# Score banks and ring slots shared out anew: two double maxima in flight, the query product two groups ahead

## The chip, the cores and the metric

One core of one Trainium2 chip runs the whole program. The metric is device time in microseconds, the median of three runs. The engines are TensorE (PE, its weight loads PEld), VectorE (DVE), ScalarE (ACT), GpSimd (POOL) and SyncE (SP), which only issues transfers.

## What is computed

Four images of 4096 tokens, 64 wide, in three stages, all in float32:

```python
# 1. tokens: a 3x3 convolution whose nine weights per pixel are computed from the pixel
y = relu(batchnorm(conv1x1(x)));  w = conv2_w @ y + conv2_b
h = sum over the nine taps of shifted(x) * w
# 2. attention, one head, on layernorm(h)
scores = (q @ k.T) / 8;  prob = softmax(scores), rows with q[0] or k[0] of zero masked
h = h + (prob @ v) @ Wo.T + bo
# 3. eight experts with a capacity, the first choice of softmax(layernorm(h) @ gate_w)
h = h + expert(layernorm(h)) * probability, tokens over the capacity dropped
```

## The kernel before

**Stages.** A start computes the first image's tokens, layer norm, transposed tokens `xT`, and what its first group of queries needs. Then a stream of 32 groups (four images, eight groups of 512 queries each) does the attention, with everything else of the images laid into it; an end and a loop over pairs of experts follow. Every engine has its program written out by hand, and the engines meet only at semaphores.

**A group and its 16 steps** (`group`, one for each engine). A step takes 256 keys. TensorE writes the scores of 256 keys by 512 queries into two banks of PSUM: three pairs of products (lines 755, 757, 763; high part of the keys with high part of the queries, low with high, high with low). The pair of line 763 brings the negative row maximum in as well (`q2`), so it waits for that in step 0. ScalarE takes the exponential of both banks (line 934, into `p32`). TensorE multiplies it with the values three steps later (`weigh`, line 677, into `ps_o`). The scores have four banks, `ps_s`, two for each of two steps: before step n, TensorE waits for the exponential of step n-2 (line 752).

**The ring.** The row maxima of group t+1 are made while group t runs, from 16 double entries "A": TensorE multiplies 128 queries by 1024 keys into both banks of `ps_a` (`a_products`, line 589), VectorE reduces them to two maxima per query (`reduce_a`, line 1145). The same two banks take the other entries of the ring: a tap "t" (`tap_product`, line 595; VectorE multiplies it with the shifted image, lines 1130 and 1138; POOL adds it to `h`, line 504), gate logits "l" (lines 605 and 1195), a count "c". A single entry takes one bank, a double entry both. A product waits until the bank's last user has been read (`ring_free`, line 578). The lists `RING` say at which step of which kind of group the entries stand; the first entry of a step, if it is an "A", comes right behind the scores (`early`), the others behind the value products and the bank work (`late`).

**The bank ps_m.** One more bank serves many small products in turn; `BANK` says at which step. "q" is the query product of the next group (`u_product`, line 572; ScalarE copies its high part into `q1`, line 895; VectorE subtracts for the low part, line 1160). "conv" is the small convolution of the next image (line 618; ScalarE line 873; VectorE `low_y`, lines 1111 and 1113). "post" projects the last group's result (line 685), after which VectorE adds it to `h` (`residual`, lines 1177 to 1182); "T" and "X" are transpositions (line 631), "mask" a test of rows (line 623). At the end of a group `max_rows` (line 638) spreads the row maxima over the columns. TensorE waits before each use until the last content of the bank has been read (`m_read`).

**VectorE's order in a step** is: the early entry, then what belongs to the bank work of the step before, then the layer norms and the routing of `between`, then the late entries.

**Kinds of group.** In each image: the first is "logits" (gate and routing of the image before; "plain" in the first image), four with "taps" of the next image ("plain" in the last), then "norm", "root" (square roots of both layer norms; the first transpositions of the next image) and "keys" (the other transpositions; "last" at the very end).

Of the kernel before, what the change touches and what calls it, by code (L numbers as in the profile page):

```python
# [61 lines left out]
def tower(nc, x, conv1_w, conv1_b, bn_gamma, bn_beta, bn_mean, bn_var, conv2_w, conv2_b,  # L62
# [31 lines left out]
    PLAIN = ["", "", "A", "AA", "A", "A", "A", "A", "AA", "A", "A", "AA", "A", "A", "A", "", ""]  # L94
    RING = {
        "plain": PLAIN, "last": [""] * 17,
        "norm": ["", "", "", "A", "A", "AA", "A", "AA", "A", "AA", "", "AA", "A", "A", "AA", "", ""],
        "root": ["", "", "A", "A", "AA", "A", "A", "AA", "AA", "", "AA", "", "A", "A", "AA", "", ""],
        "taps": ["", "", "A", "A", "At", "At", "At", "A", "AtA", "At", "AtA", "At", "AtA", "At", "A", "", ""],
        "keys": PLAIN,  # L100
        "logits": ["", "", "Al", "Al", "Al", "AA", "Al", "AAl", "Al", "AA", "AA", "Al", "AAl", "", "", "", "c"],
# [6 lines left out]
        "taps": {0: "q", 1: "conv", 6: "post"},  # L108
        "root": {0: "q", 5: "post", 12: "T0", 13: "T1", 14: "T2", 15: "T3"},
        "keys": {0: "q", 1: "T4", 2: "T5", 3: "T6", 4: "T7", 6: "post", 9: "mask"},  # L110
        "logits": {0: "q", 1: "X0", 2: "X1", 3: "X2", 4: "post", 5: "X3", 6: "X4", 7: "X5", 10: "X6", 11: "X7"},
    }
    BANK["norm"] = BANK["plain"]
    R32 = 4
# [5 lines left out]
    with ExitStack() as ctx:  # L120
# [13 lines left out]
        ps_s = psum("ps_s", [P, 4, 512])  # L134
        ps_a = psum("ps_a", [P, 2, 512])
# [51 lines left out]
        q1 = sb("q1", [P, 2, GQ], F32R)  # L187
        q2 = sb("q2", [P, 2, GQ], F32R)
        qlo = sb("qlo", [P, GQ])
# [120 lines left out]
        def places_of(entries_so_far):  # L310

            return len(entries_so_far) + entries_so_far.count("A")

        TAP_ENTRIES = PCH * TAPS
        START = TAP_ENTRIES + QT * KC
        count = {kind: places_of("".join(RING[kind])) for kind in RING}
        assert count["plain"] == count["norm"] == count["root"] == count["keys"] == QT * KC
        assert count["taps"] == QT * KC + TAPS and count["logits"] == QT * KC + KC + 1
# [31 lines left out]
        def bank_at(kind, j, first, more):  # L350

            what = BANK[kind].get(j)
            if what == "post" and first or what and what[0] == "T" and not more:
                return None
            return what

# [107 lines left out]
        def _(pool):  # L464
# [41 lines left out]
            def start():  # L506
                for i in range(PCH):
                    for kk in range(1, TAPS):
                        add_tap(0, i, 0, i * TAPS + kk, kk)
                pool.wait_ge(zero_out, 16 * FILLS)  # L510
# [43 lines left out]
        def _(pe):  # L554
# [20 lines left out]
            def ring_free(base, p):  # L575
                if p >= 2:

                    pe.wait_ge(a_used, base + p - 1)
# [3 lines left out]
            def a_products(base, p, t, a):  # L582
# [3 lines left out]
                for half in range(2):  # L586
                    ring_free(base, p + half)
                for half, rows in enumerate(HALVES):
                    pe.matmul(ps_a[:, (p + half) % 2, :], q1[rows, t % 2, qt * P:(qt + 1) * P],  # L589
                              xT[rows, x, 0, c * 512:(c + 1) * 512], start=True, stop=True).then_inc(a_full, 1)  # L590

            def tap_product(base, p, par, k):
                ring_free(base, p)
                for part in range(2):
                    mm = pe.matmul(ps_a[:, p % 2, :], tapw[:, part, CENTER_FIRST[k], :, :], y[:, par, :],  # L595
                                   start=(part == 0), stop=(part == 1))
                mm.then_inc(a_full, 1)

            def logits_product(base, p, im, c):
                ring_free(base, p)  # L600
                pe.wait_ge(x2_ready, KC * im + c + 1)
                for m in range(2):
                    for v in range(2):
                        at = (2 * v + m) * P
                        mm = pe.matmul(ps_a[:, p % 2, m * 4 * E:(m + 1) * 4 * E], y[:, c % 2, at:at + P], gw_p[:],
                                       start=(v == 0), stop=(v == 1))
                mm.then_inc(a_full, 1)

            def count_product(base, p, im):

                ring_free(base, p)
                pe.wait_ge(cp_ready, im + 1)
                pe.matmul(ps_a[:, p % 2, 0:E], before[:], cum[:, 1, N - 1, :], start=True, stop=False)
                pe.matmul(ps_a[:, p % 2, 0:E], ones[:], carry[:], start=False, stop=True).then_inc(a_full, 1)
# [27 lines left out]
            def start():  # L642
# [3 lines left out]
                for i in range(PCH):  # L646
# [3 lines left out]
                    for k in range(TAPS):  # L650
                        tap_product(0, i * TAPS + k, i % 2, k)
# [5 lines left out]
                for c in range(1, KC):  # L657
                    transposed(c, xt_full)
                    pe.wait_ge(xt_ready, c + 1)
                    if c % 2 == 1:  # L660
                        if c + 1 == KC:
                            mask_product(0)
                        for i in range(QT):
                            a = c // 2 * QT + i
                            a_products(0, TAP_ENTRIES + 2 * a, 0, a)
# [23 lines left out]
            def m_read(im, g, what):  # L689
# [6 lines left out]
                if what == "q":  # L696
                    return q_ready, t + 2
# [791 lines left out]
```

## Time and profile before

| | us |
|---|---|
| median of three runs | 2230.73 (2227.2 to 2232.35) |
| profiled execution: time | 2229.53 |
| profiled execution: span on the core | 2227.8 |
| mean granted TensorE clock | 0.884 |

| engine | busy us | share of the span |
|---|---|---|
| TensorE | 1734.2 | 78% |
| VectorE | 1211.3 | 54% |
| ScalarE | 709.1 | 32% |
| POOL | 456.4 | 20% |

The profile is of one execution. Busy time is the time in which at least one instruction of the engine was running; the ends of TensorE's products are modelled, since they are pipelined. The granted clock is the share of TensorE's full speed: 1.00 is 2.4 GHz, 0.50 is 1.2 GHz. Beside idle time stands what ended it, as the semaphores show it. Transfers play no part in the stream: they move 1 to 40 GB/s there.

### The profile page before, as it was taken

Reading aid. Unit: us, or ns where it says so; the run is one execution under the profiler, and the core shown is the slowest. Engines: PE = TensorE matmul, PEld = TensorE weight load, DVE = VectorE, ACT = ScalarE, POOL = GpSimd, SP = SyncE. Lnnn points to the kernel's source line nnn. Section 1 sums busy time; section 2 is a strip of 40 time slices with the busy share of each in tenths; the row PEclk is TensorE's granted clock in tenths of the full one; section 3 lists DMA queues with packets and bytes.
Section 4 is the critical chain, followed back from the end, with each engine's and each line's share of the span. In section 5 each row is a group of like instructions: output and inputs, shape, how many; then the busy total and the mean of one; then the engine's idle time right before and its main releaser. Section 6 shows DMA issues by size and latency. Waiting matters only on the chain.

```text
span 2227.8 us, 23286 instructions
## 1 busy us (share of the span) xinstructions
PE 1734.2 (78%) x8217; PEld 785.3 (35%) x8217; DVE 1211.3 (54%) x1794; ACT 709.1 (32%) x808; POOL 456.4 (20%) x433
## 2 busy tenths in 40 slices
PE   2438888878888888879888888888888988527774
PEld 1224333333443333334443333334333433313332
DVE  3454555566446555665465556565555455317775
ACT  0012333334333333234333332343334434203332
POOL 1500111100001222300002224000040000047776
PEclk9658999988889999889899999899899999659997
DMA  6000000010000000100000000000000000012221
GB/s 232 20 19 1 0 1 1 1 39 1 1 19 7 6 8 8 51 1 1 19 3 5 6 5 11 0 1 13 10 19 1 1 1 1 26 46 68 71 79 23
DMA packets 31817, 45.83 MB, mean 21 GB/s; under 512 B 18492, under 2 KB 19985, under 8 KB 30184
## 3 DMA queue, kind: packets, MB, share of 16 engines
q1 hardware_dynamic: 17476, 25.07, 4.1%
q0 software_dynamic: 9216, 8.78, 1.4%
q10 hardware_dynamic: 5028, 10.66, 1.3%
q8 instruction: 63, 1.03, 0.2%
q14 instruction: 34, 0.28, 0.0%
HBM read 20.88 MB, written 28.61 MB: 22 GB/s over the span
## 4 chain that ended last, share of the span: by engine, by line
PE 56%; DVE 30%; issue 7%; POOL 4%; ACTq 1%; ACT 1%; DVEq 1%; DMA 0%; POOLq 0%; SPq 0%
DVE mx L1145 17%; PE ps_o L677 15%; PE ps_a L589 9%; PE ps_s L755 7%; PE ps_s L763 4%; PE ps_a L595 4%; PE ps_s L757 4%; PE ps_o L834 2%; PE ps_m L631 2%; POOL h L504 2%; PE ps_m L685 1%; PE ps_s L825 1%; PE ps_m L572 1%; PE ps_m L623 1%; POOL slots_x L488 1%
## 5 line engine op out<-in xcount | busy, mean ns | idle before, releaser
L1145 DVE TENSOR_REDUCE mx<-ps_a 128x2 f32<-128x1024 f32 x512 | 627.1, 1225 | 503.2 <-PE ps_a L589 496.6
L934 ACT ACTIVATE p<-ps_s 128x1024 f32<-128x1024 f32 x512 | 524.4, 1024 | 1022.7 <-PE ps_s L763 1021.0
L677 PE MATMUL ps_o<-p,xn 128*64 128x512 f32 x2048 | 600.2, 667 | 0.1
L589 PE MATMUL ps_a<-xT,q 64*128 64x512 f32 x1024 | 255.2, 486 | 203.0 <-DVE mx L1145 169.1
L488 POOL DMA_INDIRECT slots_x<-xw,put_at x128 | 130.9, 1023 | 1006.2 <-DVE put_at L1248 974.4
L755 PE MATMUL ps_s<-q,xT 64*128 64x512 f32 x1024 | 261.0, 500 | 0.0
L589 PEld LDWEIGHTS ps_a<-xT,q 64*128 64x128 f32 x1024 | 112.6, 200 | 366.7 <-DVE mx L1145 270.3
L504 POOL TENSOR_TENSOR h<-h,tmp 128x504 f32<-128x504 f32 (+1 forms) x80 | 101.1, 1263 | 582.0 <-DVE tmp L1138 579.7
L763 PE MATMUL ps_s<-q,xT 64*128 64x512 f32 x1024 | 220.0, 419 | 0.0
L757 PE MATMUL ps_s<-q,xT 64*128 64x512 f32 x1024 | 217.0, 414 | 0.0
L755 PEld LDWEIGHTS ps_s<-q,xT 64*128 64x128 f32 x1024 | 103.5, 194 | 220.1 <-issue 117.5
L543 POOL DMA_INDIRECT out<-p,add_at x160 | 160.9, 1005 | 77.0 <-issue 48.4
L677 PEld LDWEIGHTS ps_o<-p,xn 128*64 128x64 f32 x2048 | 106.9, 142 | 180.9 <-issue 149.5
L595 PE MATMUL ps_a<-y,tapw 128*128 128x512 f32 x288 | 116.8, 498 | 53.6 <-DVE mx L1145 42.6
L763 PEld LDWEIGHTS ps_s<-q,xT 64*128 64x128 f32 x1024 | 106.5, 198 | 47.1 <-DVE q L1155 22.3
L595 PEld LDWEIGHTS ps_a<-y,tapw 128*128 128x128 f32 x288 | 50.3, 214 | 164.6 <-DVE mx L1145 120.3
L757 PEld LDWEIGHTS ps_s<-q,xT 64*128 64x128 f32 x1024 | 106.8, 200 | 2.8
L834 PE MATMUL ps_o<-p,xn 128*64 128x512 f32 x160 | 79.9, 624 | 28.5 <-DVE p L1454 28.5
L1138 DVE TENSOR_TENSOR tmp<-ps_a,xh 128x504 f32<-128x504 f32 (+1 forms) x80 | 54.8, 685 | 65.8 <-PE ps_a L595 59.6
L814 PE MATMUL ps_a<-ident,p 128*128 128x128 f32 x160 | 30.1, 318 | 67.5 <-DVE p L1413 67.5
L631 PE MATMUL ps_m<-ident,xhl 128*128 128x128 f32 x256 | 51.1, 333 | 38.4 <-DVE xhl L1093 22.7
L504 POOL TENSOR_TENSOR h<-h,y 128x504 f32<-128x504 f32 (+1 forms) x48 | 60.8, 1266 | 98.5 <-DVE y L1138 96.4
(174 smaller groups left out, 1239.9 us busy)
## 6 DMA issues: line engine op xcount, KB each, us to landing
slots_x<-h ACTq DMA_DIRECT2D x16, 650.0 KB, 9.7
xhl<-slots_x SPq DMA_DIRECT2D x40, 260.0 KB, 2.7
xh<-in_x SPq DMA_DIRECT2D x8, 528.0 KB, 7.7
xc<-in_x SPq DMA_DIRECT2D x8, 512.0 KB, 9.3
out<-h SPq DMA_DIRECT2D x4, 1024.0 KB, 3.9
out<-p,add_at POOLq DMA_INDIRECT x160, 2.2
slots_x<-xw,put_at POOLq DMA_INDIRECT x128, 2.2
xn<-in_L_ffn_w SPq DMA_DIRECT2D x24, 64.0 KB
```

The costliest lines, as they stand in the source:

```text
L488: pool.indirect_dma_start(slots_x, bass.IndirectOffsetOnAxis(ap=at, axis=0), rows, None, bounds_check=E * CAP - 1, oob_is_err=False).then_ ...
L504: pool.tensor_tensor(mine, mine, products[kk % 3][:, :, w0:w1_], ALU.add).then_inc(tap_added, 1)
L543: pool.indirect_dma_start(out_rows, bass.IndirectOffsetOnAxis(ap=add_at[:, c % XR, a:a + 1], axis=0), ym[:, c % XR, a, :], None, bounds_ch ...
L589: pe.matmul(ps_a[:, (p + half) % 2, :], q1[rows, t % 2, qt * P:(qt + 1) * P], xT[rows, x, 0, c * 512:(c + 1) * 512], start=True, stop=True ...
L595: mm = pe.matmul(ps_a[:, p % 2, :], tapw[:, part, CENTER_FIRST[k], :, :], y[:, par, :], start=(part == 0), stop=(part == 1))
L677: mm = pe.matmul(ps_o[D * i:D * (i + 1), :], xn[:, t // G % 2, 2 * j + i, :], p32[:, j % R32, i * 512:(i + 1) * 512], start=(j == 0), stop ...
L755: pe.matmul(ps_s[:, 2 * (j % 2) + half, :], xT[rows, x, 0, keys], q1[rows, t % 2, :], start=True, stop=False)
L757: pe.matmul(ps_s[:, 2 * (j % 2) + half, :], xT[rows, x, 1, keys], q1[rows, t % 2, :], start=False, stop=False)
L763: pe.matmul(ps_s[:, 2 * (j % 2) + half, :], xT[rows, x, 0, keys], q2[rows, t % 2, :], start=False, stop=True).then_inc(s_full, 1)
L834: mm = pe.matmul(ps_o[0:D, :], w2s[:, c // CH, f, :], hid[:, c % 2, f, :], start=(f == 0), stop=(f == 1))
L934: act.activation(p32[:, j % R32, :], ps_s[:, 2 * (j % 2):2 * (j % 2) + 2, :], ACT.Exp, scale=SCALE).then_inc(p_ready, 1)
L1145: dve.tensor_reduce(mx[:, a % QT, 2 * (a // QT):2 * (a // QT) + 2], ps_a[:], AX.X, ALU.max).then_inc(a_used, 2)
```

## The change

The six banks of `ps_s` and `ps_a` become one tensor. The scores take two of them, for one step (`SB = 1`), and the ring four (`RB = 4`). Every entry of the ring now takes two places, single ones too (`ONE = 2`), so that the ring holds two entries of any kind. The query product runs two groups ahead, in `q1` of three buffers and `qlo` of two, and the start makes the second one. With the queries ready, the double entries begin in step 0 (in step 1 of "keys") and stand one per step where they can. In groups with taps the convolution comes at step 0 and the query product at step 1, the other way round than before, and the taps begin two steps earlier; in "root" the query product stands between the first two transpositions, and one transposition moves to "keys". The expert loop keeps the banks it had under new names.

```diff
-    PLAIN = ["", "", "A", "AA", "A", "A", "A", "A", "AA", "A", "A", "AA", "A", "A", "A", "", ""]
+    PLAIN = ["A", "A", "A", "A", "A", "A", "A", "A", "AA", "A", "A", "A", "A", "A", "A", "", ""]
     RING = {
         "plain": PLAIN, "last": [""] * 17,
-        "norm": ["", "", "", "A", "A", "AA", "A", "AA", "A", "AA", "", "AA", "A", "A", "AA", "", ""],
-        "root": ["", "", "A", "A", "AA", "A", "A", "AA", "AA", "", "AA", "", "A", "A", "AA", "", ""],
-        "taps": ["", "", "A", "A", "At", "At", "At", "A", "AtA", "At", "AtA", "At", "AtA", "At", "A", "", ""],
-        "keys": PLAIN,
-        "logits": ["", "", "Al", "Al", "Al", "AA", "Al", "AAl", "Al", "AA", "AA", "Al", "AAl", "", "", "", "c"],
+        "norm": ["A", "A", "", "A", "AA", "A", "AA", "A", "A", "AA", "", "A", "AA", "", "A", "", ""],
+        "root": ["A", "A", "A", "AA", "A", "A", "A", "", "AA", "", "AA", "", "AA", "A", "A", "", ""],
+        "taps": ["A", "A", "At", "At", "At", "At", "At", "A", "At", "At", "At", "At", "AA", "A", "A", "", ""],
+        "keys": ["", "A", "A", "AA", "A", "A", "A", "A", "", "AA", "A", "", "AA", "AA", "A", "", ""],
+        "logits": ["A", "A", "Al", "Al", "Al", "A", "AlA", "Al", "AlA", "A", "AA", "Al", "Al", "", "", "", "c"],
     }
 ...
-        "taps": {0: "q", 1: "conv", 6: "post"},
-        "root": {0: "q", 5: "post", 12: "T0", 13: "T1", 14: "T2", 15: "T3"},
-        "keys": {0: "q", 1: "T4", 2: "T5", 3: "T6", 4: "T7", 6: "post", 9: "mask"},
+        "taps": {0: "conv", 1: "q", 6: "post"},
+        "root": {5: "post", 12: "T0", 13: "q", 14: "T1", 15: "T2"},
+        "keys": {0: "q", 1: "T3", 2: "T4", 3: "T5", 4: "T6", 5: "T7", 6: "post", 9: "mask"},
 ...
+    RB = 4
+    SB = 1
+    ONE = RB // 2
 ...
-        ps_s = psum("ps_s", [P, 4, 512])
-        ps_a = psum("ps_a", [P, 2, 512])
+        ps_sa = psum("ps_sa", [P, 6, 512])
+        ps_s = ps_sa[:, 0:2 * SB, :]
+        ps_a = ps_sa[:, 2 * SB:2 * SB + RB, :]
 ...
-            return len(entries_so_far) + entries_so_far.count("A")
+            return ONE * len(entries_so_far) + (2 - ONE) * entries_so_far.count("A")
 ...
-            def ring_free(base, p):
-                if p >= 2:
-                    pe.wait_ge(a_used, base + p - 1)
+            def ring_free(at):
+                if at >= RB:
+                    pe.wait_ge(a_used, at - RB + 1)
 ...
+                    if c == 1:
+                        u_product(1)
+                        pe.wait_ge(q_ready, 2)
 ...
-                    u_product(t + 1)
+                    u_product(t + 2)
 ...
-                    if step >= 2:
-                        pe.wait_ge(p_ready, step - 1)
+                    if step >= SB:
+                        pe.wait_ge(p_ready, step - SB + 1)
 ...
-                        pe.matmul(ps_s[:, 2 * (j % 2) + half, :], xT[rows, x, 0, keys], q1[rows, t % 2, :], start=True, stop=False)
+                        pe.matmul(ps_s[:, 2 * (j % SB) + half, :], xT[rows, x, 0, keys], q1[rows, t % 3, :], start=True, stop=False)
 ...
-                dve.tensor_reduce(mx[:, a % QT, 2 * (a // QT):2 * (a // QT) + 2], ps_a[:], AX.X, ALU.max).then_inc(a_used, 2)
+                dve.tensor_reduce(mx[:, a % QT, 2 * (a // QT):2 * (a // QT) + 2], a_pair(base + p), AX.X, ALU.max).then_inc(a_used, 2)
```

## Rows read from the trace of the kernel before

**Rows 1.** The page's chain that ended last, by line: shares of the span.

```profile
DVE mx L1145 17%; PE ps_o L677 15%; PE ps_a L589 9%; PE ps_s L755 7%; PE ps_s L763 4%; PE ps_a L595 4%; PE ps_s L757 4%; PE ps_o L834 2%; PE ps_m L631 2%; POOL h L504 2%; PE ps_m L685 1%; PE ps_s L825 1%; PE ps_m L572 1%; PE ps_m L623 1%; POOL slots_x L488 1%
```

**Rows 2.** Busy by stretch: stream; plain, taps, norm, root, keys, logits; last image's norm; last.

```profile
core 0: us, PE busy (x) PEld busy (x) DVE busy (x) ACT busy (x) POOL busy (x), PEclk, DMA share, GB/s
185.20:1905.00 1719.80, 1476.43 (x7288) 649.19 (x7288) 947.84 (x1152) 614.74 (x658) 221.11 (x192) 0.92 0.03 8
1648.87:1691.31 42.44, 38.19 (x211) 16.61 (x212) 22.76 (x24) 17.48 (x19) 0.75 (x1) 1.00 0.01 2
1206.49:1264.54 58.05, 49.70 (x231) 20.90 (x232) 30.44 (x35) 18.26 (x19) 16.03 (x14) 0.94 0.02 5
919.38:975.87 56.49, 45.58 (x211) 18.71 (x212) 36.61 (x37) 17.43 (x19) 6.46 (x4) 0.85 0.09 26
975.87:1026.38 50.51, 41.98 (x227) 18.92 (x228) 33.17 (x38) 22.68 (x26) 0.00 (x0) 0.93 0.00 1
1026.38:1081.95 55.57, 50.23 (x259) 25.96 (x260) 26.39 (x30) 19.65 (x23) 0.00 (x0) 0.88 0.00 1
1081.95:1148.54 66.59, 56.88 (x279) 27.97 (x280) 37.31 (x69) 25.23 (x31) 0.00 (x0) 0.82 0.04 16
1776.39:1827.61 51.22, 42.65 (x211) 18.09 (x212) 28.41 (x31) 17.44 (x18) 0.00 (x0) 0.90 0.00 1
...
1876.34:1904.73 28.39, 28.39 (x156) 10.86 (x154) 4.34 (x7) 15.82 (x17) 0.00 (x0) 1.00 0.00 1
```

**Rows 3.** Waits in the stream: who waited for whom, total us, times, longest.

```profile
PE ps_a L589 <- DVE mx L1145: 151.2, 163, 3.8
```

**Rows 4.** Timeline of a taps step: start, length, instruction, idle before it.

```profile
1250.00 1.23 DVE L1145 TENSOR_REDUCE mx<-ps_a 128x2 f32<-128x1024 f32 x1 [0.76 <-PE ps_a L589]
...
1251.28 0.73 PE L595 MATMUL ps_a<-y,tapw 128*128 128x512 f32 x2 [0.38 <-DVE mx L1145]
1252.05 0.69 DVE L1138 TENSOR_TENSOR tmp<-ps_a,xh 128x512 f32<-128x512 f32 x1 [0.82 <-PE ps_a L595]
...
1252.88 0.51 PE L589 MATMUL ps_a<-xT,q 64*128 64x512 f32 x2 [0.87 <-DVE tmp L1138]
```

**Rows 5.** Timeline: a step with one entry; a step with the projection; a group's end.

```profile
199.00 0.50 PE L755 MATMUL ps_s<-q,xT 64*128 64x512 f32 x2
...
200.04 1.02 ACT L934 ACTIVATE p<-ps_s 128x1024 f32<-128x1024 f32 x1 [1.11 <-PE ps_s L763]
...
1045.58 1.02 ACT L934 ACTIVATE p<-ps_s 128x1024 f32<-128x1024 f32 x1 [2.15 <-PE ps_s L763]
...
1264.54 1.03 ACT L934 ACTIVATE p<-ps_s 128x1024 f32<-128x1024 f32 x1 [2.69 <-PE ps_s L763]
```

**Rows 6.** Timeline: an exponential, and the score product that waited for it.

```profile
188.43 1.02 ACT L934 ACTIVATE p<-ps_s 128x1024 f32<-128x1024 f32 x1 [1.01 <-PE ps_s L763]
...
189.50 0.19 PEld L755 LDWEIGHTS ps_s<-q,xT 64*128 64x128 f32 x2 [0.35 <-ACT p L934]
```

**Rows 7.** Timeline of a taps group's first steps: query product, low_y on VectorE.

```profile
342.21 0.95 PE L572 MATMUL ps_m<-xT,wq_p 128*128 128x256 f32 x6
...
348.66 0.82 DVE L1111 TENSOR_SCALAR y<-ps_m,bn_scale,bn_bias 64x512 f32<-64x512 f32 x1
349.51 0.69 DVE L1113 SCALAR_TENSOR_TENSOR y<-y 64x512 fp32r<-64x512 f32 x1
```

**Rows 8.** An idle of TensorE (timeline), and the stretch right behind it (busy by stretch).

```profile
1420.68 0.50 PE L589 MATMUL ps_a<-xT,q 64*128 64x512 f32 x2 [2.17 <-DVE mx L1145]
...
1421.09:1424.51 3.42, 3.18 (x14) 1.17 (x10) 2.17 (x2) 1.02 (x1) 0.00 (x0) 0.50 0.02 5
```

**Rows 9.** Timeline of VectorE in a norm group: first and last of the layer norm's burst.

```profile
917.91 2.28 DVE L1058 TENSOR_REDUCE ln_s<-h 128x32 f32<-128x2048 f32 x1
...
928.57 0.18 DVE L1073 TENSOR_SCALAR var<-ln_q 128x32 f32<-128x32 f32 x1
```

**Rows 10.** Timeline of the start: one of its 16 reductions.

```profile
135.76 1.23 DVE L1145 TENSOR_REDUCE mx<-ps_a 128x2 f32<-128x1024 f32 x1 [1.05 <-PE ps_a L589]
```

## What the change was predicted to do

> **What bounds the kernel now.** I read the page's chain first, then idle time of TensorE by stretch, then who ended it, then single steps. The chain goes through TensorE and, for 17%, through line 1145, the reduction that empties the ring [rows 1]. The stream of 32 groups lasts 1719.8 us, of which TensorE shows 1476.4 busy: 243 us idle, the only large sum to be had [rows 2]. It is spread over every kind of group: 4.3 us of 42.4 in a plain group, 8.4 of 58.1 in one with taps, 10.9 of 56.5 in a norm group; none in the last, which has no ring entries [rows 2]. Line 589 waiting for line 1145 is its largest part, 151 us in 163 waits [rows 3]. A step of a taps group shows why: the reduction starts 0.76 after its engine's last work, runs 1.23, and only then do the tap's two products start (TensorE idle 0.38); their multiplication runs 0.69, and the next double entry waits for it (idle 0.87) [rows 4]. The ring holds one entry, so TensorE and VectorE take turns. Neither is full: VectorE is busy 30.4 of 58.1 us [rows 2]. The lost time also lowers the clock: it is 0.94 in that taps group, 0.85, 0.88 and 0.82 in norm, keys and logits, 1.00 in plain [rows 2].
>
> **The change, part by part.** Step lengths are from one start of an exponential to the next.
>
> *A ring of two entries.* A product now needs the slot of the entry before the last, so it waits only when VectorE is a whole entry late. A step with one double entry takes 1.02 + 1.11 = 2.13 when nothing waits [rows 5]; a step without entries 28.39/15 = 1.89 [rows 2]; so an entry costs TensorE 0.24. A tap's two products show 0.73, tail included [rows 4]; I take 0.7, a step with both 2.84. VectorE needs 1.23 + 0.69 and two hand-overs, about 2.1, in such a step [rows 4]: it is hidden, and TensorE sets the pace.
>
> *One pair of score banks.* This adds a wait: a step's first score product (line 755) waits for the exponential of the step just before. Queued behind it on TensorE are that step's entry, its products with the values and its bank work; ScalarE waits for the scores. The loop is 1.04 from line 755 to the exponential, 1.02 of exponential [rows 5], and the way back to line 755, which the trace shows once with TensorE idle: exponential over at 189.45, weights loaded at 189.50, 0.05 [rows 6]. Sum 2.11, against 2.13 for a step with an entry: free there, plus 0.22 in a step without one. Work behind the scores (entry, value products) covers it; without that cover a step would cost the exposed 1.07 more. The last group has no entries: 14 or so steps by 0.22 or more at its start, +4 us. The Trainium skill, *Perfetto Trace Analysis*, section Matmuls, speaks against this part: "Independent matmul groups should rotate through different PSUM banks so the ACT/DVE evacuation of one overlaps the next group's matmuls". By that sentence every step would show its exponential; the rows disagree as long as an entry stands between two scores. What it would make of the time is the slow rival below.
>
> *Double entries from step 0, one per step.* The number stays 16. A plain group becomes: 13 steps of 2.13, one with two entries 2.37, the one with the projection 3.17, the group's end 3.71 [rows 5], sum 37.0 against 42.4. The query product costs 0.95 [rows 7]; in step 0 it and the entry lie under the score loop. Five such groups gain 5.2 each, 26.
>
> *Taps groups: convolution at step 0, query product at step 1.* Here the order turns against the kernel. Both use the one bank ps_m, so the query product at step 1 must wait for low_y. VectorE now has the second double entry ahead of low_y: the score loop brings step 1's scores some 1.7 us after line 763 of step 0 and this product near 2.6, the reduction (0.5 later, 1.23 long) ends near 4.4, then 0.82 + 0.69 [rows 7] give 6.0. TensorE is through with its value products at 3.9. New idle: 2.05 us, with scores, entries and values queued behind; before, only the projection five steps later waited for it. Sum of the group: step 0 2.3, step 1 2.13 + 0.9 + 2.05 = 5.1, nine steps of 2.84 = 25.6, projection 1.0, three of 2.13, one of 2.37, end 3.7: 46.4. And the clock: an idle of 2.17 was followed by 3.4 us at 0.50 [rows 8], that is 1.2 GHz instead of 2.4. From nothing up to 3.4 us lost where twice that stretch follows, I take 2.5: 48.9 against 58.0. Twelve groups gain 9.1 each, 109.
>
> *Norm groups.* The layer norm's burst holds VectorE from 917.91 to 928.75, 10.8 us [rows 9]. With two entries ahead of it, it ends near 13.9 after line 763, the third reduction at 15.3; TensorE reaches the second half of step 4, which needs that slot, at 10.2. So 5.1 us idle stays. Steps 37.6 + 5.1 + about 0.9 of smaller waits + 3.9 of half clock = 47.5 against 56.8, the mean of three (56.5 the one in [rows 2]): gain 28. The last image's norm group has no burst: 38.5 against 51.2 [rows 2], 13.
>
> *Root, keys, logits.* Here I take off idle and clock loss (one minus the clock, times the window [rows 2]) and put back what must stay. Root: 50.5 - 8.5 - 3.5 = 38.5; about 5.3 of idle stays (square root and its statistics, first transposed rows, and a new wait of the transposition for the query product's low half), 1.3 of score loop, 3.4 of half clock: 48.5, four gain 8. Keys: 55.6 - 5.3 - 6.7 = 43.5, back 1.6 idle, 1.9 of loops and double entries, 3.4 clock: 50.4 (mean before about 54.5), three gain 12. Logits: 66.6 - 9.7 - 12 = 44.9; back 6.9 idle (residual ahead of the fourth transposition, square root, second statistics), 4 clock, 1.2 loops: 57 against 66, three gain 27. These are estimates from windows and are the least certain.
>
> *The start.* Its 16 entries run at 1.05 + 1.23 = 2.28 [rows 10]; with two in flight VectorE's 1.23 and a hand-over set the pace, which frees about 3.3 per four entries, 13; the second query product with its copy and subtraction, waited for, costs about 3 at half clock. Gain 10. POOL's adds follow the taps in the same order and have room (16 of 58 us busy [rows 2]); SP's queue and the expert phase from 1905 on keep their order: nothing.
>
> **Sum.** 26 + 109 + 28 + 13 + 8 + 12 + 27 + 10 - 4 = 229. The profiled span 2227.8 becomes 1998.8; with the 1.7 around it (2229.5 - 2227.8) 2000.5; the median of the runs lies 1.2 above the profiled one: 2001.7, say 2002.
>
> **Rivals.**
> *The new taps wait costs no clock*, or falls short: 12 x 2.5 = 30 less, 1972. For it: an idle costs clock only where the clock falls, and a taps group with 8.4 us of idle lost no more than 0.06 of its 58 us [rows 2]. Against: 2.05 in one piece [rows 8]. If norm, keys and logits keep full clock as well, some 25 less still.
> *The idle moves on.* TensorE's busy time, whose ends are modelled, bounds a taps group at 49.7 - 0.06 x 58 = 46.2 [rows 2], to which 2.05, the loop and the clock are added: 51. With 1.2 a plain group and 8 more in bursts that fill the second slot too, 12 x 2.1 + 5 x 1.2 + 8 = 39 more: 2041.
> *Slower: the score loop.* One mechanism: the exponential of each step lies open between two scores, because TensorE's entry and value products end before it. Its price is 1.07 a step, 512 steps, 548 us: 2550 at the worst. It outweighs the 229 from 0.45 a step on, a loop of 2.58 instead of 2.11. Rows 5 and 6 speak against it. By the skill's sentence it would go so; the trace so far does not agree.
> *The change doesn't do what it says:* reductions, not slots, set the pace, and two entries in flight wait like one: 2230. Against it: VectorE 52% busy in a taps group [rows 2].
>
> **Chances.** Forecast 0.58; clock kept 0.15; idle moves on 0.21; slower 0.04; no effect 0.02. About 0.2% (4.5 us) is what a measurement of this kernel tells from no change. Faster 0.94, same 0.02, slower 0.04. The range reaches to both neighbours, with the unknown clock losses and the bounds of a tap (0.65 to 0.73, 108 of them, 9 us): 1955 to 2050.
>
> **What would show it.** Plain groups near 37 us and line 589 hardly waiting for line 1145; line 755 waiting for line 934 for some tenths in steps without an entry; taps groups near 49, with line 572 of step 1 waiting about 2 us for line 1113 and a half-clock stretch behind it; in norm groups one idle of 5 us at the fifth entry. Wrong if plain steps with an entry take clearly more than 2.15, or if reductions run back to back and TensorE still waits.

## The result, and the profile after

The changed kernel takes 1941.99 us (median of 4 runs, 1939.28 to 1944.04), the kernel before 2228.97 (4 runs): a ratio of 0.871, 95% interval 0.869 to 0.873. The forecast was 2002, with a range of 1955 to 2050: the right sign and mechanism, but 60 us too little gain, 13 us outside the range. The profiled execution took 1941.55 with a span of 1939.8; that is 288.0 less than the span of before, where the sum said 229.

The page's chain of the changed kernel, by line, which answers [rows 1]: the reduction (now line 1162) has gone from 17% to 2%, and the chain lies on TensorE.

```profile
PE ps_o L693 12%; PE ps_sa L770 5%; PE ps_sa L602 3%; PE ps_sa L778 3%; PE ps_sa L772 3%; PE ps_o L849 3%; DVE mx L1162 2%; ACT p L951 2%; PE ps_sa L840 1%; PE ps_m L644 1%; POOL slots_x L501 1%; PE ps_sa L608 1%; PE ps_sa L829 1%; PE ps_m L701 1%; DVE p L1471 1%
```

Busy time by stretch in the changed kernel, against [rows 2]: the stream; a plain group; two groups with taps; a norm, a root, a keys and a logits group; the last image's norm and root; the last group.

```profile
core 0: us, PE busy (x) PEld busy (x) DVE busy (x) ACT busy (x) POOL busy (x), PEclk, DMA share, GB/s
174.85:1616.65 1441.80, 1354.10 (x7284) 607.74 (x7284) 936.36 (x1151) 617.19 (x657) 215.38 (x192) 0.97 0.03 9
1388.40:1425.40 37.00, 36.96 (x214) 16.12 (x210) 22.56 (x24) 17.57 (x18) 8.13 (x9) 1.00 0.03 9
259.34:306.82 47.48, 45.49 (x232) 19.48 (x230) 30.24 (x35) 18.34 (x19) 10.09 (x8) 0.96 0.00 1
306.82:352.79 45.97, 43.98 (x232) 19.07 (x230) 30.15 (x35) 18.34 (x19) 10.10 (x8) 1.00 0.00 1
781.38:828.24 46.86, 41.76 (x212) 18.38 (x210) 37.12 (x37) 17.54 (x19) 1.89 (x2) 0.89 0.02 7
828.24:874.07 45.83, 40.65 (x223) 17.94 (x222) 32.77 (x38) 22.17 (x25) 0.00 (x0) 0.96 0.00 1
874.07:921.05 46.98, 45.39 (x264) 22.37 (x264) 26.21 (x30) 20.23 (x23) 0.00 (x0) 0.96 0.00 1
921.05:974.34 53.29, 47.66 (x280) 24.75 (x278) 36.75 (x69) 25.32 (x30) 0.00 (x0) 0.97 0.05 20
1503.42:1541.53 38.11, 37.46 (x212) 16.15 (x210) 27.84 (x31) 17.53 (x18) 0.00 (x0) 1.00 0.00 1
1541.53:1583.20 41.67, 38.02 (x204) 15.87 (x202) 27.09 (x32) 19.76 (x21) 0.00 (x0) 0.96 0.00 1
1583.20:1615.62 32.42, 29.58 (x156) 11.14 (x158) 4.33 (x7) 15.91 (x16) 0.00 (x0) 1.00 0.00 1
```

Two columns are to be read together. TensorE's idle in the stream, the window less its busy time, has fallen from 243 us to 87.7. And its busy time has fallen too, from 1476 to 1354, although it does the same products (but for one query product, now in the start): they run at a mean clock of 0.97 instead of 0.92. By these two clocks 1476 would become 1476 x 0.92 / 0.97 = 1400, so the clock accounts for about 76 of the 122 us; where the rest comes from was not followed.

What TensorE still waits for in the stream (engine, tile and line, releaser: us, times, longest), against [rows 3]:

```profile
PE ps_m L585 <- DVE y L1130: 24.9, 12, 2.5
PE ps_sa L770 <- ACT p L951: 16.2, 15, 2.0
PE ps_sa L602 <- DVE mx L1162: 15.0, 6, 4.7
PE ps_m L644 <- DVE qlo L1177: 9.1, 9, 1.0
PE ps_m L644 <- DVE h L1199: 6.2, 3, 2.1
```

The ring's 151.2 us have become 15.0, nearly all of it the one wait of 4.7 in each of three norm groups. The first row is new: the query product (line 585) of the twelve taps groups, waiting for the low half of the convolution (line 1130). In the timeline of one of them, two reductions are followed by the two parts of that low half, and TensorE, through with its value products at 262.74 (line 693), starts the query product 1.99 later:

```profile
259.71 1.22 DVE L1162 TENSOR_REDUCE mx<-ps_sa 128x2 f32<-128x1024 f32 x1 [1.71 <-PE ps_sa L602]
...
261.66 1.08 PE L693 MATMUL ps_o<-p,xn 128*64 128x512 f32 x4
261.86 1.23 DVE L1162 TENSOR_REDUCE mx<-ps_sa 128x2 f32<-128x1024 f32 x1 [0.93 <-PE ps_sa L602]
263.12 0.82 DVE L1128 TENSOR_SCALAR y<-ps_m,bn_scale,bn_bias 64x512 f32<-64x512 f32 x1
263.98 0.69 DVE L1130 SCALAR_TENSOR_TENSOR y<-y 64x512 fp32r<-64x512 f32 x1
264.72 0.96 PE L585 MATMUL ps_m<-xT,wq_p 128*128 128x256 f32 x6 [1.99 <-DVE y L1130]
```

The stretch that follows (busy by stretch) has a granted clock of 0.50, that is 1.2 GHz instead of 2.4:

```profile
266.20:269.60 3.40, 3.40 (x11) 1.08 (x8) 1.92 (x2) 1.58 (x3) 0.00 (x0) 0.50 0.00 0
```

### The profile page after: what moved, and what is told of

Read it like the earlier page. It is cut to its first block, busy times and chain, and to the rows that moved or that the text cites. A ratio compares the mean times of both kernels' runs of the same rounds, so it can differ in the third digit from the quotient of the medians.

```text
span 1939.8 us, 23368 instructions
## 1 busy us (share of the span) xinstructions
PE 1611.8 (83%) x8217; PEld 743.6 (38%) x8217; DVE 1198.9 (62%) x1794; ACT 711.5 (37%) x808; POOL 450.2 (23%) x433
## 4 chain that ended last, share of the span: by engine, by line
PE 38%; DVE 9%; issue 4%; ACT 2%; POOL 2%; DVEq 0%; DMA 0%; POOLq 0%; ACTq 0%; SPq 0%
PE ps_o L693 12%; PE ps_sa L770 5%; PE ps_sa L602 3%; PE ps_sa L778 3%; PE ps_sa L772 3%; PE ps_o L849 3%; DVE mx L1162 2%; ACT p L951 2%; PE ps_sa L840 1%; PE ps_m L644 1%; POOL slots_x L501 1%; PE ps_sa L608 1%; PE ps_sa L829 1%; PE ps_m L701 1%; DVE p L1471 1%
## 5 line engine op out<-in xcount | busy, mean ns | idle before, releaser
L1162 DVE TENSOR_REDUCE mx<-ps_sa 128x2 f32<-128x1024 f32 x512 | 619.1, 1223 | 351.1 <-PE ps_sa L602 345.5
L951 ACT ACTIVATE p<-ps_sa 128x1024 f32<-128x1024 f32 x512 | 523.9, 1023 | 719.3 <-PE ps_sa L778 717.4
L770 PE MATMUL ps_sa<-q,xT 64*128 64x512 f32 x1024 | 254.4, 493 | 22.0 <-ACT p L951 16.2
L602 PE MATMUL ps_sa<-xT,q 64*128 64x512 f32 x1024 | 223.2, 432 | 29.3 <-DVE mx L1162 20.7
L778 PE MATMUL ps_sa<-q,xT 64*128 64x512 f32 x1024 | 210.9, 407 | 0.0
L772 PE MATMUL ps_sa<-q,xT 64*128 64x512 f32 x1024 | 208.1, 402 | 0.0
L770 PEld LDWEIGHTS ps_sa<-q,xT 64*128 64x128 f32 x1024 | 98.0, 188 | 250.1 <-ACT p L951 193.9
L602 PEld LDWEIGHTS ps_sa<-xT,q 64*128 64x128 f32 x1024 | 102.4, 195 | 104.8 <-DVE mx L1162 46.8
L608 PE MATMUL ps_sa<-y,tapw 128*128 128x512 f32 x288 | 110.5, 472 | 13.1 <-DVE y L1130 7.5
L778 PEld LDWEIGHTS ps_sa<-q,xT 64*128 64x128 f32 x1024 | 99.6, 190 | 47.5 <-DVE q L1172 23.1
L772 PEld LDWEIGHTS ps_sa<-q,xT 64*128 64x128 f32 x1024 | 100.0, 191 | 3.3
L608 PEld LDWEIGHTS ps_sa<-y,tapw 128*128 128x128 f32 x288 | 47.3, 202 | 112.7 <-issue 85.9
L829 PE MATMUL ps_sa<-ident,p 128*128 128x128 f32 x160 | 30.2, 319 | 67.7 <-DVE p L1430 67.7
L1155 DVE TENSOR_TENSOR tmp<-ps_sa,xh 128x504 f32<-128x504 f32 (+1 forms) x80 | 54.7, 684 | 43.0 <-PE ps_sa L608 36.7
```

Source lines behind the costliest of these rows:

```text
L602: pe.matmul(a_bank(base + p + half), q1[rows, t % 3, qt * P:(qt + 1) * P], xT[rows, x, 0, c * 512:(c + 1) * 512], start=True, stop=True).t ...
L608: mm = pe.matmul(a_bank(base + p), tapw[:, part, CENTER_FIRST[k], :, :], y[:, par, :], start=(part == 0), stop=(part == 1))
L770: pe.matmul(ps_s[:, 2 * (j % SB) + half, :], xT[rows, x, 0, keys], q1[rows, t % 3, :], start=True, stop=False)
L772: pe.matmul(ps_s[:, 2 * (j % SB) + half, :], xT[rows, x, 1, keys], q1[rows, t % 3, :], start=False, stop=False)
L778: pe.matmul(ps_s[:, 2 * (j % SB) + half, :], xT[rows, x, 0, keys], q2[rows, t % 2, :], start=False, stop=True).then_inc(s_full, 1)
L951: act.activation(p32[:, j % R32, :], ps_s[:, 2 * (j % SB):2 * (j % SB) + 2, :], ACT.Exp, scale=SCALE).then_inc(p_ready, 1)
```

## The experiments

The theory to be tried is the prediction's: a second slot in the ring frees TensorE from the turns with VectorE, and the new order is what lets the slot be used. The rivals: the order alone does it; the bank split alone does it and the order is neutral or does harm; and, for the 60 us, the clock was put in wrongly.

### The order alone, the banks alone, the score pair alone

The order without the banks is the changed kernel with the old split:

```diff
-    RB = 4
-    SB = 1
+    RB = 2
+    SB = 2
```

> Only the order of the change (query product two groups ahead, double entries from step 0 spread one per step, convolution ahead of the query product in taps groups), on the old banks: a ring that holds one double entry (two banks), two pairs of score banks. Theory 1, the second slot frees TensorE: a lone double entry of a plain group does not wait in a ring of one either (VectorE's 1.23 and its hand-overs end within a step of 2.13), so plain groups keep most of the gain, about 38.3 instead of 42.4 us; but a tap in the same step as a double entry waits for that entry's reduction and the next entry for the tap's multiplication, 0.5 to 0.8 us in each of nine steps, so taps groups stay near 54 (58.0 before, 47.3 after). Sum: 2230 - 5 x 4 - 12 x 4 - some 75 in norm, root, keys, logits and the start = 2060 to 2100. Rival, the order gives the gain: within 1% of the changed kernel, 1930 to 1960. Rival, the order alone is worth nothing without a slot: 2200 to 2240.

Measured: 2150.36, ratio 0.9635 (0.961 to 0.966). None of the three expectations.

The banks without the order: all the old lists of `RING` and `BANK` (those of taps groups are shown), and the query product one group ahead (`AHEAD = 1`, in every line that counts groups; the start makes one).

```diff
-        "taps": ["A", "A", "At", "At", "At", "At", "At", "A", "At", "At", "At", "At", "AA", "A", "A", "", ""],
+        "taps": ["", "", "A", "A", "At", "At", "At", "A", "AtA", "At", "AtA", "At", "AtA", "At", "A", "", ""],
...
-        "taps": {0: "conv", 1: "q", 6: "post"},
+        "taps": {0: "q", 1: "conv", 6: "post"},
...
-                    u_product(t + 2)
+                    u_product(t + AHEAD)
```

> Only the banks of the change (a ring of four banks that holds two double entries, one pair of score banks), on the order of before: query product one group ahead, entries from step 2 with the old places of the double ones, query product at step 0 and convolution at step 1 in taps groups. Theory 1, the second slot frees TensorE: line 589's waits go whatever the order, plain groups near 37.3; and taps groups lack the new wait of 2.0 us of line 585 for the low half of the convolution together with the half clock behind it, so near 44.3 instead of 47.3, which is 36 us in twelve: 1900 to 1925 in all, faster than the whole change (1942). Rival, the order is half of the gain (without it the pairs of double entries fill the second slot and queue again): 2000 to 2080. Third outcome, within 0.5% of 1942: the order is neutral.

Measured: 1908.83, ratio 0.856 (0.854 to 0.858): inside the first expectation, and faster than the whole change.

The score pair without the second slot is that kernel with the ring at its old size:

```diff
-    RB = 4
+    RB = 2
```

> Only the loss of the change: one pair of score banks instead of two, everything else (ring of one entry, old order) as before. The score loop was worked out as 1.04 + 1.02 + 0.05 = 2.11 us, against 1.89 for a step without an entry. Theory: it costs 0.22 in a step without entries and nothing in one with an entry or with a wait for the ring; with 4 such steps in most groups (32 x 4 x 0.22 = 28) and 3 to 4 in the last group: 2230 + 10 to 30 = 2240 to 2260. Rival, an exponential lies open in each step that waits for the ring (the scores of the next step no longer run ahead of the wait): 0.3 us or more in each of some 160 waits, 2280 or more. Below 2230 would speak against both.

Measured: 2230.4 against 2228.07, ratio 1.000 (0.998 to 1.002): no difference, 10 us below the expectation. Against the run before it, which differs in the size of the ring alone, the second slot is worth 2230.4 - 1908.83 = 322 us.

The table has the sum of each kind of group in us, from the start of the first exponential of a group to that of the next (the last group: to the end of its last one), and the start ahead of the first, all from the profiled executions.

| kind (number) | before | order | banks | both |
|---|---|---|---|---|
| start | 185.3 | 188.7 | 172.2 | 174.9 |
| plain (5) | 211.7 | 197.8 | 188.5 | 185.0 |
| taps (12) | 695.8 | 666.1 | 540.5 | 567.1 |
| norm (4) | 221.6 | 204.6 | 167.8 | 176.8 |
| root (4) | 200.6 | 201.2 | 184.7 | 180.7 |
| keys (3) | 163.5 | 155.7 | 138.5 | 141.0 |
| logits (3) | 197.8 | 185.7 | 156.6 | 157.7 |
| last | 29.4 | 29.3 | 33.4 | 33.4 |

With the order alone, a plain and a taps group (busy by stretch, as above):

```profile
1589.60:1628.84 39.24, 37.55 (x212) 16.30 (x210) 22.65 (x24) 17.57 (x18) 2.07 (x3) 1.00 0.01 3
282.87:338.86 55.99, 48.38 (x232) 20.40 (x230) 30.42 (x35) 18.34 (x20) 10.13 (x8) 0.97 0.00 1
```

And what TensorE waits for in its stream (columns as above):

```profile
PE ps_sa L602 <- DVE mx L1162: 114.1, 126, 6.6
PE ps_sa L608 <- DVE mx L1162: 46.0, 91, 1.6
PE ps_m L585 <- DVE y L1130: 23.8, 12, 2.0
```

A lone double entry per step hardly waits with one slot (39.2, expected 38.3), but a tap beside an entry does (line 608, 91 times), and a burst on VectorE still stops TensorE at once: root gains nothing and norm 17, where some 75 were expected of norm, root, keys, logits and the start together. They gave 17.0 - 0.6 + 7.8 + 12.1 - 3.4 = 33. Taps groups gave 30 of the 48 expected, plain ones 14 of 20.

With the banks alone, a plain, a taps and a norm group, and then the ring's waits in the stream:

```profile
1351.76:1389.17 37.41, 37.03 (x211) 16.20 (x212) 22.47 (x24) 17.47 (x18) 4.89 (x5) 1.00 0.02 6
256.11:301.15 45.04, 44.11 (x231) 19.29 (x232) 29.87 (x35) 18.26 (x20) 10.14 (x8) 1.00 0.00 1
760.33:802.06 41.73, 38.09 (x211) 16.32 (x212) 35.60 (x37) 17.45 (x18) 6.47 (x5) 1.00 0.13 36
```

```profile
PE ps_sa L603 <- DVE mx L1158: 30.0, 34, 3.5
```

The slot takes the ring's waits from 151.2 to 30.0 whatever the order. The taps group has 0.93 of idle and full clock, and it is in taps and norm groups above all, by 26.6 and 9.1 us, that the whole change is slower. So the second slot carries the gain, this order on top of it costs 33 us, and the theory's second half falls as it stands; which part of the order costs that is tried below.

With one score pair alone, the last group shows the loss without cover, and the wait of the first score product (line 768 there) for the exponential, summed over the stream, is small:

```profile
1860.58:1893.03 32.45, 29.62 (x156) 11.17 (x158) 4.34 (x7) 15.93 (x17) 0.00 (x0) 1.00 0.00 1
```

```profile
PE ps_sa L768 <- ACT p L947: 10.5, 33, 1.1
```

Its steps take 2.11 instead of 1.90, 4 us in all, and plain groups another 4, root groups 2.4. That this doesn't show in the total is not the pair's merit: in its profiled execution, at 2219.4 the fastest of its runs, norm and keys groups took 21.6 us less than before, at a higher clock (keys 51.1 at 0.97 each, against a mean of 54.5 before, with 55.6 at 0.88 in [rows 2], but 50.8 in the one that had 0.97). Why the clock fell less there was not tried.

### The wait that the order brings in: moved, shortened, filled

The query product one step later:

```diff
-        "taps": {0: "conv", 1: "q", 6: "post"},
+        "taps": {0: "conv", 2: "q", 6: "post"},
```

> The changed kernel with one thing moved: in taps groups the query product is issued at step 2 instead of step 1, so that its wait for the low half of the convolution (1.99 us of idle TensorE in each of twelve groups) has a step of scores, an entry and value products ahead of it. Theory, the wait is removed and with it the stretch at half clock behind it: 12 x 2.0 + 12 x 1.4 = 41 us less than 1942, about 1901 (1895 to 1910). Rival, the wait goes but the clock falls anyhow: 12 x 2.0 = 24 less, about 1918. Rival, the wait only moves to the first tap, which needs the same low half: 1935 to 1945.

Measured: 1896.94, ratio 0.851 (0.848 to 0.853), 45 us below the change. A taps group, and line 585 in its timeline, which starts behind step 2's value products with no idle ahead of it (the low half of the convolution was done at 260.66):

```profile
255.37:299.03 43.66, 43.66 (x232) 18.99 (x230) 30.07 (x35) 18.23 (x19) 10.09 (x8) 1.00 0.00 1
```

```profile
259.80 1.08 PE L693 MATMUL ps_o<-p,xn 128*64 128x512 f32 x4
259.97 0.69 DVE L1130 SCALAR_TENSOR_TENSOR y<-y 64x512 fp32r<-64x512 f32 x1
...
260.81 0.97 PE L585 MATMUL ps_m<-xT,wq_p 128*128 128x256 f32 x6
```

TensorE is now busy for all of the 43.66. The wait is gone (0.8 us is left in all, in two of the twelve groups), and with it the half clock: all twelve ran at 1.00. Taps groups give 42 of the 45 us. And the kernel is now 12 us faster than the banks alone (1908.83): what cost 33 us was not the order as such, but above all this one wait in it.

What makes the wait: one entry moved away from ahead of the low half.

```diff
-        "taps": ["A", "A", "At", ...
+        "taps": ["A", "", "At", ...
...
-        ... "At", "AA", "A", "A", "", ""],
+        ... "At", "AA", "AA", "A", "", ""],
```

> The changed kernel with one double entry of each taps group moved from step 1 to step 13, so that the low half of the convolution has no second reduction (1.23 us) ahead of it on VectorE; the query product stays at step 1. Theory of the prediction (the new wait of 2.0 us is made by the entry at step 1 standing ahead of the subtraction on VectorE): the wait falls by about 1.2 to 0.8, and most half-clock stretches behind it go; a second step with two entries costs 0.24: 12 x (1.2 + 0.7 - 0.1) = 20 less, 1915 to 1928. Rival, the wait comes from the place of the convolution and the query product alone, whatever is ahead: 1940 to 1946.

Measured: 1910.65, ratio 0.856 (0.854 to 0.859), a little below the expected range. The reduction of step 1 is gone from ahead of line 1128, and the wait is 0.55 instead of 1.99 (in ten of the twelve groups; 1.6 instead of 2.5 in the other two):

```profile
258.96 0.82 DVE L1128 TENSOR_SCALAR y<-ps_m,bn_scale,bn_bias 64x512 f32<-64x512 f32 x1 [0.52 <-ACT y L888]
...
259.81 0.69 DVE L1130 SCALAR_TENSOR_TENSOR y<-y 64x512 fp32r<-64x512 f32 x1
260.56 0.96 PE L585 MATMUL ps_m<-xT,wq_p 128*128 128x256 f32 x6 [0.55 <-DVE y L1130]
```

So of the 1.99, 1.44 came from the entry ahead on VectorE, as the prediction said; the other 0.55 is what this place of the query product costs by itself. All twelve taps groups ran at clock 1.00.

What the idle costs beside its own length: the idle filled with needless products, so that every wait ends when it did (`fill_ring` writes them into the slot of the entry after next, `fill_m` into the idle bank `ps_m`).

```diff
...
+                    if kind == "taps" and what == "q":
+                        fill_ring(base + 4, t + 1, 8)
+                    if kind == "norm" and j == 4 and more:
+                        fill_m(t, 18)
                     if what:
                         pe.wait_ge(*m_read(im, g, last_bank))
```

> The changed kernel with its two largest waits filled, not removed: in taps groups, ahead of line 585's wait at step 1, TensorE does eight needless double products (0.24 each, 1.9 in all, into the slot of the entry after next, which is free and is written again later); in norm groups, at step 4 ahead of the wait for the ring, 18 needless products of 512 columns (3.8 in all) into the idle bank of the bank work. Nothing is needed sooner, the waits end when they did. Theory, the idle itself takes the clock down: the taps groups that lost 1.4 us at half clock (nine of twelve) come down to the 46.0 of the others, and the three norm groups lose up to 1.7 each: 12 to 20 us less, 1922 to 1930. Rival, the clock falls for another reason (the stretch of products at step 0, or the engine's load in general): 1938 to 1946. If the fillers only delay: above 1946.

Measured: 1920.65, ratio 0.860 (0.858 to 0.862): 21 us below the change, just past the theory's end. A taps and a norm group, and the fillers (line 610) with the query product behind them:

```profile
211.64:257.61 45.97, 45.97 (x248) 20.49 (x246) 30.16 (x35) 18.35 (x20) 10.09 (x8) 1.00 0.00 1
769.86:812.93 43.07, 42.07 (x230) 19.56 (x228) 36.99 (x37) 17.54 (x18) 1.90 (x2) 1.00 0.03 10
```

```profile
214.93 2.14 PE L610 MATMUL ps_sa<-xT,q 64*128 64x512 f32 x16
...
216.23 0.69 DVE L1146 SCALAR_TENSOR_TENSOR y<-y 64x512 fp32r<-64x512 f32 x1
217.00 0.95 PE L585 MATMUL ps_m<-xT,wq_p 128*128 128x256 f32 x6
```

The query product still starts 5.4 us after the group's start, as in the changed kernel. The taps groups fall from a mean of 47.26 to 46.03, and the same norm group from 46.86 to 43.07, both at full clock. This isolates the clock's price: 1.2 us a taps group on average, 1.5 where one stretch follows (47.48 against 45.97), 3.8 in that norm group, whose clock of 0.89 over 46.86 us means some 10 us at 0.50.

### Further places

With the query product at step 2, the norm list without entries at step 5 and with its double ones behind step 6, and the transpositions of keys groups one step later, with their entries from step 0:

```diff
-        "norm": ["A", "A", "", "A", "AA", "A", "AA", "A", "A", "AA", "", "A", "AA", "", "A", "", ""],
+        "norm": ["A", "A", "", "A", "A", "", "A", "AA", "AA", "AA", "A", "A", "AA", "", "A", "", ""],
...
-        "keys": {0: "q", 1: "T3", 2: "T4", 3: "T5", 4: "T6", 5: "T7", 6: "post", 9: "mask"},
+        "keys": {0: "q", 2: "T3", 3: "T4", 4: "T5", 5: "T6", 6: "T7", 7: "post", 9: "mask"},
...
-        "keys": ["", "A", "A", "AA", "A", "A", "A", "A", "", "AA", "A", "", "AA", "AA", "A", "", ""],
+        "keys": ["A", "A", "A", "A", "A", "A", "A", "A", "", "A", "A", "A", "AA", "A", "AA", "", ""],
```

> The query product at step 2 in taps groups, and two more lists spread by what the traces show: in norm groups no entry at step 5 and the double ones only after step 6, behind the layer norm's burst; in keys groups the transpositions from step 2 on (one step between the query product and the first of them, which waited 1.0 us for its low half) and entries from step 0. Expected from the groups: norm 3 x 4 less (the burst's wait of 5 us becomes 1 to 2), keys 3 x 1.5 less: 1897 - 16 = 1881 (1875 to 1890). Rival, VectorE is full in norm groups (37 us busy of 44 to 47) and the wait only moves to the group's end: 1890 to 1900.

Measured: 1881.33, ratio 0.842 (0.840 to 0.845): the fastest of all, 61 us below the change. A norm group, 46.86 in the changed kernel:

```profile
745.52:785.79 40.27, 37.72 (x212) 16.27 (x210) 36.87 (x37) 17.54 (x18) 1.90 (x2) 1.00 0.03 9
```

Keys groups gave little: 139.9 for the three instead of 141.0, as one of them ran at a clock of 0.93.

In the last one, besides, the fourth transposition of logits groups came a step later, and so did ScalarE's square root in root groups:

```diff
-        "logits": {0: "q", 1: "X0", 2: "X1", 3: "X2", 4: "post", 5: "X3", 6: "X4", 7: "X5", 10: "X6", 11: "X7"},
+        "logits": {0: "q", 1: "X0", 2: "X1", 3: "X2", 4: "post", 6: "X3", 7: "X4", 8: "X5", 10: "X6", 11: "X7"},
...
-        "logits": ["A", "A", "Al", "Al", "Al", "A", "AlA", "Al", "AlA", "A", "AA", "Al", "Al", "", "", "", "c"],
+        "logits": ["A", "A", "Al", "Al", "Al", "A", "AA", "Al", "AlA", "Al", "AA", "Al", "Al", "", "", "", "c"],
...
-                    if kind == "root" and j == 8:
+                    if kind == "root" and j == 9:
```

> As the kernel with the new lists in norm and keys groups, and besides: in logits groups the fourth transposition at step 6 instead of 5 (it waited 2.07 us for the residual), with the two behind it and their entries; in root groups ScalarE's square root one step later, behind the exponential of step 9, so that with the one pair of score banks the next exponential does not stand behind a wait for the statistics (line 770 waited 3.1 us there). Expected: logits 3 x 2 less, root 4 x 1.5 to 3 less: 8 to 16 less than without, about 1870. Rival, what waits for the square root then waits one step longer (the transpositions at step 12) and takes it back: within 4 us of the other.

Measured: 1886.16 (1879.61 to 1893.28), ratio 0.845 (0.842 to 0.849): no gain over the one before, 5 us above it in the median with runs that overlap. The expected gain did not come; that is nearest to the rival, though its wait is the smaller part of what happened. TensorE's waits in a logits group, first without and then with this edit:

```profile
PE ps_sa L602 <- DVE lg L1212: 2.4, 2, 1.5
PE ps_m L644 <- DVE h L1199: 2.1, 1, 2.1
PE ps_m L644 <- DVE qlo L1177: 1.0, 1, 1.0
```

```profile
PE ps_sa L602 <- DVE mx L1162: 3.4, 1, 3.4
PE ps_m L644 <- DVE qlo L1177: 1.0, 1, 1.0
PE ps_sa L602 <- DVE lg L1212: 0.6, 1, 0.6
```

The wait for the residual (line 1199) is gone, and the ring waits 3.4 for a reduction instead: the double entry now stands at step 6, behind the second statistics on VectorE. TensorE's idle fell by 0.5 a group at most, but all three logits groups now have a stretch at half clock, where two of the three had none: 158.7 us for the three instead of 156.1. In root groups step 8 fell from 4.25 to 2.36 and step 9 rose to 3.9, from 2.6 or less; the first transposition behind it then waits 2.2 in each of three groups, instead of 1.8, 1.8 and 0.3, as the rival said. The four take 182.0 instead of 182.4.

## Why the prediction was right and wrong

**Right: what was bound, and by what it is replaced.** A plain group was worked out at 37.0 and took 36.99; the step with a tap at 2.84 and took 2.81; the start at 10 less (13 for the slots, 3 back for the second query product) and gave 10.4 (13.0 less with the banks alone, 3.4 more with the order alone); the last group at 4 more and gave 4.05; the last image's norm at 38.5 and took 38.1. The new wait in taps groups was found ahead, at 2.05, with its line and its cause: it is 1.99, and moving the entry away took 1.44 of it. The idle of norm groups was put at 5.1 and is 4.7. A taps group without the clock was worked out at 46.4; two of the three that kept full clock took 45.97, the third, with a longer wait, 46.49.

**Right: one pair of score banks is nearly free.** The loop of 2.11 is what the last group's steps take, and in a step with an entry nothing shows (2.13 in plain groups, as before). The quoted sentence of the Trainium skill (*Perfetto Trace Analysis*, section Matmuls) holds here for the last group, 28.39 against 32.45; where an entry stands between two scores and ScalarE has only its exponentials to do, the trace does not agree. It is less free in root groups, where the prediction put in 1.3 for it: there line 770 waits 2.9 us for the exponential, 0.9 at step 1 and 2.0 at step 10, for an exponential that ScalarE does behind the square root. That is 11.6 of the 16.2 us in the row of line 770 above, in four groups; the kernels with two pairs show no such wait. In one root group of the changed kernel TensorE's waits begin with:

```profile
PE ps_sa L770 <- ACT p L951: 2.9, 2, 2.0
```

**Wrong: what the half clock costs.** This step failed, in its size: the idles came, and the half clock behind most of them, but the clock's terms in the sum were about twice too high. A stretch of 3.4 us at 0.50 does half of its work, so its price is about half its length at most. In taps groups the prediction says so itself (3.4 lost "where twice that stretch follows") and takes 2.5; for root and keys groups it puts in 3.4 and for logits groups 4, which is one stretch at its full length or two in every group, and it doesn't say which. Measured, a stretch costs 1.5, and only nine of the twelve taps groups had one or, once, two: a mean of 1.2. Each root and keys group had one, two of the three logits groups had one and the third none. With 1.7, half of the length, for each of these, that is 12 x 1.3 = 16 us for taps, 4 x 1.7 = 7 for root, 3 x 1.7 = 5 for keys, 12 - 2 x 1.7 = 9 for logits; norm lost 3.2 on average (against the filled kernel) instead of 3.9, 2 in all. Together some 39 of the 59 that the sum lacks. That 1.7 is not too little, other runs show: the last image's root group, 41.67 with a stretch, took 40.28 without one in the run with the entry moved, and a keys group of the fastest kernel 46.01 with one and 47.56 with two, at the same idle:

```profile
1510.82:1551.10 40.28, 36.51 (x204) 15.29 (x202) 27.09 (x32) 19.77 (x21) 0.00 (x0) 1.00 0.00 1
...
472.66:518.67 46.01, 45.65 (x264) 22.50 (x262) 27.56 (x31) 20.34 (x24) 0.00 (x0) 0.96 0.00 1
833.18:880.74 47.56, 47.20 (x264) 23.77 (x262) 27.56 (x31) 20.34 (x23) 0.00 (x0) 0.93 0.00 1
```

The rival of the kept clock lay on this side (1972, and some 25 less if norm, keys and logits groups kept theirs too), but as something that might happen, not as a price put in twice too high, and the range ended between the two.

**Wrong: what stays in root, keys and logits.** Most of the rest of the 59. The last image's root group was taken like the other three, 50.5 before and 48.5 after; it has no transpositions and took 48.7 before and 41.7 after: 7 us gained instead of 2, and 3.4 of the difference lie beyond its clock term. In keys groups 1.9 of "loops and double entries" was put on top of TensorE's busy time, which holds the entries already: the exposed loop is 0.5. In logits groups 5.1 to 5.6 of idle stayed instead of 6.9. These three make some 12; the remaining 8 are small differences spread over all kinds of groups, which weren't followed.

**Not seen: that the order takes some of the gain back.** The prediction judged the change as a whole and priced the taps wait at 4.5 a group, correctly named; it did not ask what the same banks give with the old order. The comparison shows 33 us. In taps groups the old order has the query product ahead of the convolution: its low half has nothing ahead of it on VectorE, and the low half of the convolution, which a reduction still precedes, has nothing waiting for its bank until the projection at step 6. In norm groups it has no entry in steps 0 to 2; that this is what shortens their idle was not tried by itself.

## What to carry to other kernels

Where two engines hand one buffer to and fro, as here, a second buffer was worth far more than a new order of the work (322 us against 78 for the order alone); take it from the resource whose users have other work between two uses, and check the one stretch in which they have not. Once the buffer is there, spread the work again by the new trace: an entry moved early can land ahead of a short operation on the other engine that a shared bank waits for. Price a half-clock stretch at half its length at most (1.4 to 1.5 us for 3.4 here), and count one by one the idle pieces that it follows.

## What was not expected of the hardware

An idle of the same length did not always bring the clock down. In the changed kernel, nine of the twelve taps groups had a half-clock stretch after the wait, and three had none: two with 1.99 like most of the nine, and one with 2.51, while another with 2.52 had two stretches. Filled with products, none of twelve fell; shortened to 0.55, none either, and with 1.60 and 1.63 in two of them they stayed at full clock as well. What decides among equal idles stays open; no run tried it.
